# Narrower state rows, one matmul per spread in the first scan, and weight products computed in the front

## The diff under test

For the first scan the states go in two halves of 8. A half has 32 rows (4 chunks x 8 states), and the weights of B and C are repacked by GpSimd (`wparts`, four copies) so that a matmul yields the 32 rows four times. High, second and third bf16 parts then share one 128-row tile, as in the second scan. So B and C each take two projections and each spread is one matmul; the chain of cut, subtract, cut, subtract is done once for each half on VectorE (B) and GpSimd (C). `sel0` has 8 column blocks instead of 16 and is built by eight copies from `pick32`, which lies in the last table. The products of weights (`combine_pe`) move ahead of the first Mamba, in place of five filler matmuls there, their own three fillers go, and ScalarE copies them out before it starts on u.

```diff
         def mamba_in_pe(pe, s):
...
             pe.matmul(bank(MAMBA_BANK["dt"]), wdt[s], u[:], start=True, stop=True).then_inc(m["dt_ps"], 1)
+            if s == 0:
+                pe.wait_ge(const["wparts"], 2 * HALVES)
             for g in range(GROUPS[s]):
-                w = W[("l0_wB", "l0_wC")[g]] if s == 0 else W["l2_wBC"]
-                pe.matmul(bank(MAMBA_BANK["parts"][g]), w, u[:], start=True, stop=True).then_inc(m["parts_ps"], 1)
+                for h in range(SPLITS[s]):
+                    w = wparts[:, g, h, :] if s == 0 else W["l2_wBC"]
+                    ins = pe.matmul(psum[:, MAMBA_BANK["parts"][g], L * h:L * h + L], w, u[:], start=True, stop=True)
+                ins.then_inc(m["parts_ps"], 1)
 
         def spread(pe, s, which, n, out):
 
             if s == 0:
-                pe.matmul(out, sel0[0:64, n, :], split[0:64, which, :], start=True, stop=False)
-                return pe.matmul(out, sel0[:, n, :], rest[:, which, :], start=False, stop=True)
-            return pe.matmul(out, sel2[:, which * NS + n, :], split[:, 0, :], start=True, stop=True)
+                h, k = divmod(n, NS // HALVES)
+                return pe.matmul(out, sel0[:, k, :], split[:, which, h, :], start=True, stop=True)
+            return pe.matmul(out, sel2[:, which * NS + n, :], split[:, 0, 0, :], start=True, stop=True)
@@ gpsimd
             group_rsqrt_pool(pool, 0)
-            pool.wait_ge(loaded["early"], 16)
-            pool.tensor_tensor(sel0[:], W["pick16"].unsqueeze(2).to_broadcast([P, NS, P]),
-                               W["same_chunk"].unsqueeze(1).to_broadcast([P, NS, P]), ALU.mult).then_inc(const["sel0"], 1)
             pool.wait_ge(loaded["mid"], 16)
+            half = NS // HALVES
+            for g, w in enumerate((W["l0_wB"], W["l0_wC"])):
+                for h in range(HALVES):
+                    one = w[:, 0:CHUNKS * NS].rearrange("p (c k) -> p c k", c=CHUNKS)[:, :, half * h:half * h + half]
+                    pool.tensor_copy(wparts[:, g, h, :].rearrange("p (q c k) -> p q c k", q=P // 32, c=CHUNKS),
+                                     one.unsqueeze(1).to_broadcast([P, P // 32, CHUNKS, half])).then_inc(const["wparts"], 1)
             pool.tensor_scalar(diag_D[0][:], W["ident"], W["l0_D"], None, ALU.mult).then_inc(const["diag0"], 1)
-            split_c_pool(pool)
-            drive_pool(pool, 0)
+            pool.wait_ge(loaded["late"], 16)
+            for n in range(half):
+                ins = pool.tensor_copy(sel0[:, n, :].rearrange("p (c d) -> p c d", c=CHUNKS),
+                                       W["pick32"][:, n::half].unsqueeze(2).to_broadcast([P, CHUNKS, DI]))
+            ins.then_inc(const["sel0"], 1)
+            for k in range(HALVES):
+                split_c_pool(pool, k)
+                pool.wait_ge(MB["c_third"], k + 1)
+                drive_pool(pool, 0, k)
@@ tensor
             pe.matmul(bank(1, 64), W["mean64"], sq[:], start=True, stop=True).then_inc(LN["a"]["var"], 1)
-            keep_warm(pe, 5, 5)
+            combine_pe(pe)
             mamba_in_pe(pe, 0)
@@ mamba_scan_pe, combine_pe
             pe.matmul(bank(MAMBA_BANK["y"]), diag_D[s][:], u[:], start=True, stop=False)
             if s == 0:
-                combine_pe(pe)
+                pe.wait_ge(m["left"], HALVES)
                 pe.wait_ge(m["c_third"], 1)
             spread_group(pe, s, 1, 0, C_BANK[0])
...
             at = MAMBA_BANK["combined"]
-            pe.wait_ge(MB["v"], nth(0, "v", 1))
-            keep_warm(pe, at, 3)
+            pe.wait_ge(loaded["mid"], 16)
@@ scalar
             act.preload_act_table_set(SILU)
+            act.wait_ge(combined_ps, 1)
+            act.copy(combined[:], psum[:, MAMBA_BANK["combined"], 0:3 * 64 + P + 2]).then_inc(combined_sb, 1)
@@ split_dve
+            for h in range(SPLITS[s]):
+                part = psum[:, MAMBA_BANK["parts"][0], L * h:L * h + L]
+                dve.tensor_copy(split[:, 0, h, :], part).then_inc(m["high"], 1)
+                dve.wait_ge(m["high"], nth(s, "high", h + 1))
+                dve.tensor_tensor(left[64:P, 0, h, :], part[64:P], split[64:P, 0, h, :], ALU.subtract).then_inc(m["left"], 1)
+                dve.wait_ge(m["left"], nth(s, "left", h + 1))
+                dve.tensor_copy(split[64:P, 0, h, :], left[64:P, 0, h, :]).then_inc(m["second"], 1)
+                dve.wait_ge(m["second"], nth(s, "second", h + 1))
+                dve.tensor_tensor(split[96:P, 0, h, :], left[96:P, 0, h, :], split[96:P, 0, h, :], ALU.subtract).then_inc(m["third"], 1)
```

More of the change, by code:

```diff
@@ L38 @@
 POOL_GROUPS = (1, 3)
+HALVES = 2
 GN_EPS = LN_EPS = BN_EPS = 1e-5
@@ L125, in build @@
             sb(k, [P, L]) for k in ("u", "sz", "v_sb_dt", "abs_v", "e_v", "w_v", "ln_w", "line", "dt", "dtu", "y2"))
[L126 to L130, removed]
+        split = sb("split", [P, 2, HALVES, L], BF16)
+        left = sb("left", [P, 2, HALVES, L])
+        c_sb = sb("c_sb", [P, HALVES, L])
+        sel0 = sb("sel0", [P, NS // HALVES, P], BF16)
+        wparts = sb("wparts", [P, 2, HALVES, P])
         sel2 = sb("sel2", [P, 2 * NS, P], BF16)
@@ L181, in build @@
         GROUPS = {0: 2, 2: 1}
+        SPLITS = {0: HALVES, 2: 1}
         def sems(prefix, names):
@@ L187, in build @@
         stored = sem("stored")
-        const = sems("const", ("zeros", "eps", "neg_half", "xs", "decay", "wconv0", "wdt0", "sel0", "wconv2", "sel2",
+        const = sems("const", ("zeros", "eps", "neg_half", "xs", "decay", "wconv0", "wdt0", "wparts", "sel0", "wconv2", "sel2",
                                "side", "bias", "xpad", "push", "ones", "diag0", "diag2", "fc1_bias", "xsk", "bn"))
@@ L193, in build @@
         xs_ready = {s: sems(f"xs{s}", ("low", "high")) for s in (0, 2)}
-        MB_COUNTS = {**{k: 1 for k in ("gates", "sz", "conv", "u", "dt_ps", "abs", "exp", "ln", "v", "w", "line", "rounded", "high",
-                                       "dt", "dtu", "alog", "expA", "negA", "y2", "left", "second", "third", "c_copied",
-                                       "c_high", "c_left", "c_second", "c_third")},
+        MB_COUNTS = {**{k: 1 for k in ("gates", "sz", "conv", "u", "dt_ps", "abs", "exp", "ln", "v", "w", "line", "rounded",
+                                       "dt", "dtu", "alog", "expA", "negA", "y2", "c_copied", "c_high")},
+                     **{k: SPLITS[0] for k in ("high", "left", "second", "third", "c_left", "c_second", "c_third")},
                      "parts_ps": GROUPS[0],
@@ L218, in build @@
         GN_BANK = [7, 7, 7, 0]
-        MAMBA_BANK = {"conv": 2, "gates": 3, "dt": 7, "parts": (4, 5), "y": 6, "combined": 7}
+        MAMBA_BANK = {"conv": 2, "gates": 3, "dt": 7, "parts": (4, 5), "y": 6, "combined": 6}
         B_BANK, C_BANK = {0: 0, 1: 2, 2: 0, 3: 0}, {0: 4, 1: 2, 2: 4, 3: 2}
@@ L267, in group_rsqrt_pool, with split_c_pool, drive_pool @@
             pool.tensor_tensor(gn_rs[:], gn_var[:], neg_half[:], ALU.pow).then_inc(n["rs"], 1)
-        def split_c_pool(pool):
-            m = MB
+        def split_c_pool(pool, h):
+            m, third = MB, slice(96, P)
+            if h == 0:
+                pool.wait_ge(const["sel0"], 1)
+            else:
+                pool.wait_ge(m["pool_driven"], h)
             pool.wait_ge(m["c_copied"], 1)
             pool.wait_ge(m["c_high"], 1)
[L274 to L286, removed]
+            pool.tensor_tensor(left[64:P, 1, h, :], c_sb[64:P, h, :], split[64:P, 1, h, :], ALU.subtract).then_inc(m["c_left"], 1)
+            pool.wait_ge(m["c_left"], h + 1)
+            pool.tensor_copy(split[64:P, 1, h, :], left[64:P, 1, h, :]).then_inc(m["c_second"], 1)
+            pool.wait_ge(m["c_second"], h + 1)
+            pool.tensor_tensor(split[third, 1, h, :], left[third, 1, h, :], split[third, 1, h, :],
+                               ALU.subtract).then_inc(m["c_third"], 1)
+        def drive_pool(pool, s, k):
+            m, g = MB, POOL_GROUPS[k]
+            pool.wait_ge(m["dtu"], nth(s, "dtu", 1))
+            pool.wait_ge(m["b_copied"], nth(s, "b_copied", k + 1))
+            pool.tensor_tensor(state[g], dtu[:].unsqueeze(1).to_broadcast([P, PER, L]), b_copy[g][:],
+                               ALU.mult).then_inc(m["pool_driven"], 1)
         def entropy_pool(pool, k):
@@ L363, in _ @@
             group_rsqrt_pool(pool, 2)
-            drive_pool(pool, 2)
+            for k in range(len(POOL_GROUPS)):
+                drive_pool(pool, 2, k)
             group_rsqrt_pool(pool, 3)
@@ L393, in mamba_in_pe @@
                 pe.wait_ge(const["wdt0"], 1)
-                pe.wait_ge(loaded["mid"], 16)
             pe.matmul(bank(MAMBA_BANK["dt"]), wdt[s], u[:], start=True, stop=True).then_inc(m["dt_ps"], 1)
+            if s == 0:
+                pe.wait_ge(const["wparts"], 2 * HALVES)
             for g in range(GROUPS[s]):
-                w = W[("l0_wB", "l0_wC")[g]] if s == 0 else W["l2_wBC"]
```

(33 more changed lines are left out.)

## The program it belongs to

```python
x = x + L0(gn(x))     # layernorm, mamba on 4 chunks, layernorm, MLP, 1x1 conv, silu
x = x + L1(gn(x))     # attention with a top-k cut, 8 heads
x = x + L2(gn(x))     # mamba, 128 inner channels
x = x + L3(gn(x))     # squeeze-excite on a wavelet mean

def mamba(x, ...):                     # L0: 32 inner channels, 16 states per chunk
    xc, z = split(x @ W_in.T)
    xc = silu(causal_conv4(xc) + b_conv)
    x_dbl = xc @ W_xproj.T             # dt, B, C
    dt = softplus(x_dbl[..., :RK] @ W_dt.T + b_dt)
    h = exp(dt * A) * h + dt * B * xc  # scan over tokens, 16 states
    y = sum_n(h * C) + xc * D
    return (y * silu(z)) @ W_outp.T
```

## Where the time went without the edit

| what | value |
|---|---|
| measured, median of 3 | 171.22 us (169.54 to 174.33) |
| the profiled execution: span of its slowest core (core 4) | 168.0 us |
| spans of its 8 cores | 162.1 to 168.0 us |
| TensorE busy; VectorE busy | 132.0 us (79%); 106.2 us (63%) |
| spread matmuls of the first scan | 32 of the first kind, 12.2 us busy, and 32 of the second, 12.4 us |
| step from one spread matmul to the next in the chain, up to 21.2 us and after 21.5 us | 0.21 us; 0.33 us |
| state sums (line 416), both scans | 64 instructions, 20.6 us busy |
| granted clock, 16 to 21 us; 21 to 30; 30 to 40; 40 to 56 | 1.00; 0.51; 0.50; 0.63 |
| granted clock, 4 to 8 us; 8 to 12; 12 to 16 | 0.94; 0.50; 0.70 |
| landing of the tables: early, mid, late | 4.2, 7.0 and 11.2 us after issues at 1.35, 1.96 and 2.43 us |

### Profiler output for the unedited kernel

One profiled execution on the slowest core, in us unless ns is written; L12 is line 12 of the kernel. 1 busy time (PEld: TensorE's weight loads), 2 busy tenths in 40 slices (PEclk: granted clock), 3 DMA queues, 4 the chain that ended last, 5 costly groups with the idle time before them and its releaser, 6 DMA issues.

```text
span 168.0 us, 1666 instructions; the slowest of 8 cores (162.1 to 168.0 us)
## 1 busy us (share of the span) xinstructions
PE 132.0 (79%) x491; PEld 69.6 (41%) x491; DVE 106.2 (63%) x288; ACT 75.5 (45%) x174; POOL 38.7 (23%) x52
## 2 busy tenths in 40 slices
PE   6268699999999689889779749898998855396720
PEld 2013345433458243578222217734554433265410
DVE  2752627280990163079997999959933368999661
ACT  3015972009000375059999996132431099920000
POOL 1740081007999200500000820000000105600010
PEclk9857955555558956999855985559999999659995
DMA  5993000000000000000000000000000000000000
GB/s 134 248 291 85 0 0 0 4 0 0 0 0 2 0 0 0 2 4 0 0 0 0 0 0 2 0 0 2 4 2 0 0 0 0 2 4 0 0 0 16
DMA packets 762, 3.37 MB, mean 20 GB/s; under 512 B 112, under 2 KB 176, under 8 KB 624
## 3 DMA queue, kind: packets, MB, share of 16 engines
q1 hardware_dynamic: 752, 3.25, 7.1%
HBM read 3.19 MB, written 0.07 MB: 19 GB/s over the span
## 4 chain that ended last, share of the span: by engine, by line
PE 52%; DVE 18%; issue 14%; ACT 9%; POOL 2%; DVEq 2%; DMA 2%; POOLq 0%; ACTq 0%
PE psum L404 6%; PE psum L416 6%; PE psum L403 6%; PE psum L555 5%; PE psum L500 4%; PE psum L371 4%; DVE top L939 3%; DVE read_all L974 3%; PE psum L510 3%; PE psum L546 2%; PE psum L491 2%; DVE xhat L836 2%; ACT decay L682 2%; PE psum L486 2%; DMA table_first<-in_first 2%
## 5 line engine op out<-in xcount | busy, mean ns | idle before, releaser
L416 PE MATMUL psum<-read_all,table_mid 128*128 128x256 f32 x64 | 20.6, 477 | 6.2 <-DVE read_all L902 6.2
L371 PE MATMUL psum<-zeros 128*128 128x512 bf16 x57 | 20.3, 510 | 1.2 <-DVE zeros L1068 1.2
L895 DVE TENSOR_TENSOR_SCAN state_all<-decay,state_all 128x1024 f32<-128x1024 f32 x8 | 19.9, 2483 | 0.5 <-ACT decay L682 0.4
L416 PEld LDWEIGHTS psum<-read_all,table_mid 128*128 128x128 f32 x64 | 14.7, 243 | 9.6 <-DVE read_all L902 7.3
L728 ACT ACTIVATE above<-attn,neg_top 128x256 bf16<-128x256 f32 x42 | 18.6, 514 | 0.0
L510 PE MATMUL psum<-above,push 128*128 128x256 bf16 x42 | 12.8, 340 | 6.3 <-ACT above L728 5.2
L267 POOL TENSOR_TENSOR gn_rs<-gn_var,neg_half 64x1 f32<-64x1 f32 x4 | 2.2, 553 | 66.3 <-DVE gn_var L832 66.3
L939 DVE MAX8 top<-psum 128x8 f32<-128x256 f32 x42 | 15.2, 420 | 1.6 <-PE psum L510 1.4
L285 POOL TENSOR_TENSOR state_all<-dtu,b_copy 128x1024 f32<-128x1024 f32 x4 | 9.6, 2410 | 22.4 <-ACT b_copy L687 15.0
L403 PE MATMUL psum<-split,sel 64*128 64x256 bf16 x32 | 12.2, 381 | 1.4 <-DVE rest L849 1.4
L682 ACT ACTIVATE decay<-dt,negA 128x255 f32<-128x255 f32 x32 | 13.2, 497 | 0.0
(11 more groups left out here) (235 smaller groups left out, 222.3 us busy)
## 6 DMA issues: line engine op xcount, KB each, us to landing
table_late<-in_late SPq DMA_DIRECT2D x1, 1216.0 KB, 11.2
table_mid<-in_mid SPq DMA_DIRECT2D x1, 749.5 KB, 7.0
table_early<-in_early SPq DMA_DIRECT2D x1, 457.0 KB, 4.2
rows<-in_rows SPq DMA_DIRECT2D x1, 352.0 KB, 12.4
rows<-in_rows SPq DMA_DIRECT2D x1, 208.0 KB, 12.5
table_first<-in_first SPq DMA_DIRECT2D x1, 128.5 KB, 2.6
out<-out_sb SPq DMA_DIRECT2D x1, 64.0 KB, 2.0
```

The source lines that it names most:

```text
L371: pe.matmul(bank(k, P, 512), zeros[:, 0:P], zeros[:], start=True, stop=True)
L416: ins = pe.matmul(bank(MAMBA_BANK["y"]), W["ident"], read[g][:, j, :], start=False, stop=(g == NCH - 1 and j == PER - 1))
L895: dve.tensor_tensor_scan(flat, decay[g][:].rearrange("p j t -> p (j t)"), flat, 0.0, ALU.mult, ALU.add).then_inc(m["scanned"], 1)
```

## Expected

The prediction took TensorE as the bound of the first scan. From 171.2 us it took 2.3 us off for the front and 10.7 us for the scan, giving 158.2 us, range 155.2 to 162.5.

## Measured

Change in run time: -5.7%.

The changed kernel took 161.19 us (median of 5 runs, 160.69 to 162.44) against 171.3 us for the kernel before (median of 5, 169.54 to 174.35); the ratio is 0.9426 (95% interval 0.935 to 0.9502). Medians here are of all executions, while the ratios leave out those that fell into a slower state of the chip. In the profiled executions the slowest core's span went from 168.0 to 160.7 us and the range over the cores from 162.1-168.0 to 156.7-160.7 us.

The account below looks back on a forecast made before the run.

Parts of the forecast that it names:

- The scan: First scan, biased dt to y: TensorE is the bound; lighter TensorE work saves 10.7 us.
- 32 fewer matmuls at 0.33 us: First scan on TensorE: the change removes 32 spread matmuls, 10.5 us.
- products and fillers of 4.3 us: First scan on TensorE: weight products and fillers between B and C go, about 4.3 us, fillers 1.49 us of it.
- 25 us of work from 20.1 us: First scan: TensorE's remaining work at half clock, ending near 46 instead of 55.75 us, 10 us saved.
- The comparison with the second scan: Biased dt to y: 37.9 us in the first scan, 23.8 us in the second with one matmul per spread.
- The front: Start of the kernel: 2.3 us less, first convolution starting near 12.5 instead of 15.4 us.
- products and clock: Front: 3.2 us of weight products wait for the middle table; lower clock loses 0.5 to 1 us more.
- The late selector: Front: normalised input on VectorE no longer beside GpSimd's selector build, about 3.4 us less.
- The way to the other side: GpSimd's twelve small copies wait for the last table; selector and C 10 us or more late, 172 us; chance of slower 0.01.

## Afterwards

### Why the prediction was right in its total and where a step failed

**The main cause.** The kernel became faster because the spreads of the first scan (the matmuls that copy a row of B or C to the partitions of its chunk) no longer go back and forth between a 64-row and a 128-row matmul. In such pairs each matmul stepped 0.21 us at full clock and 0.33 at half; matmuls of 128 rows only step 0.11 and 0.21. With the two shapes put back into the changed kernel, 64 matmuls in all, it took 167.92 us; with 64 matmuls, all of 128 rows, 161.48 us. With the weight products and their fillers put back as well, it took 170.04 us, 0.9923 (0.9849 to 0.9998) of the kernel before. What stayed changed in that run, the halved cuts, the waits and the late selector, is therefore worth 1.5% at most in sum. On the slowest profiled core the stretch from the biased dt (VectorE's first operation behind the projection of dt) to y (the product that ends the first scan) took 27.2 us after the change, 34.0 with the two shapes back, 38.6 with the products back too, and 37.9 in the kernel before.

The extra 0.10 to 0.12 us of a step is about one weight load of 0.10 us. With two shapes in turn the loads start with their own matmul, with one shape a matmul ahead; that the step grows by just this is read from the rows and not shown by a run of its own. The Trainium skill says on the page TensorEngine Tiling (Array Packing), Key Properties, that a change of tiling mode, not only of the tile, drains TensorE. By that rule each change between 64 and 128 rows would cost; the doubled step at full clock agrees, though no trace here shows the drain itself.

**The scan: size right, reason partly wrong.** The prediction took TensorE as the bound from the biased dt to y and expected 10.7 us less there; the slowest cores show 37.90 and 27.24 us, 10.7 us less. It put this down to 32 fewer matmuls at 0.33 us and to products and fillers of 4.3 us. But the count is worth nothing once the shapes are alike: with each spread issued twice the stretch took 26.9 to 27.3 us, as in the changed kernel. And the products, put back alone, left it at 26.4 to 27.3 us. The two sums may not be added: after the change VectorE sets the length (9.90 of 10 us busy from 30 to 40 us), and either part alone fits under that length. That the stretch came out to a tenth of a microsecond is luck. The prediction left TensorE 25 us of work from 20.1 us, to end near 46 us. But of the 35.7 us up to 55.75 us its own terms take off 10.5 and 4.3, which leaves 20.9 us and an end near 41 us even at half clock (an estimate), well ahead of VectorE. The comparison with the second scan, which took 23.8 us with matmuls of one shape, was the better evidence. The 3.4 us between them are mainly the second cut of B (1.7 us), B's projection that comes later at the lower clock (VectorE waits 1.2 us for it) and operations ahead of dt that are slower beside GpSimd (0.78 instead of 0.42 us each for two of them).

**The clock decides who pays.** Before, three cores took 31 us for the stretch and the slowest 37.9; on the slowest the granted clock was 0.50, the level of 1.2 GHz, from 24 to 48 us while TensorE was never idle. With the two shapes put back, a core that stayed at 2.4 GHz took 26.8 us and one at 1.2 GHz from 28 to 48 us took 34.0 us. After the change all eight lie between 26.9 and 27.4 us, though the clock still falls to 0.50 on the way (on six of them from 32 to 36 us), since VectorE is the bound at either level (busy for 3.97 of those 4 us). As the time is that of the slowest core, the levelling is most of the gain: the quickest cores won 4 us in the scan, the slowest 10.7.

**The front: the step that failed.** The prediction read 3.84 us for the normalised input beside GpSimd's 3.60 us build of the selector, took 3.4 us off for it, and gave 1.1 us back for products and clock: 2.3 us less in all. The biased dt came 2.3 us later on the slowest core, and 0.2 us earlier in the median of the cores (18.52 against 18.72 us). The first convolution was to start near 12.5 us; it started at 15.76 us on the slowest core and at 12.8 to 15.2 us on the others. Three things were mis-sized:
- The step just behind the normalised input was held by something else. In program order ScalarE and VectorE compute the decay rates (negA) first, and these need the middle table. It was there at 8.6 to 10.8 us, last on the two cores that then were the slowest. So the square of the layer norm started at 11.19 us instead of 10.93 on the slowest cores, and at 9.5 instead of 11.2 in the median. With the decay rates moved behind the layer norm, the square started at 7.96 us and the kernel took 159.62 us.
- The late selector was worth 1.5 to 2 us, not 3.4. Before, VectorE reached the decay rates at 10.3 to 11.2 us, whichever of its operations the build had held; after, at 8.6 to 10.8 us. With the old build kept in the changed kernel, unused, the biased dt came 2.0 us later in the median, and the kernel took 162.84 us against 161.48 for the doubled spreads on the same chip.
- The products and the clock took it back: from the decay rates to the biased dt 7.6 to 8.4 us before and 9.4 us after on seven of the eight cores. On the slowest core the products end at 15.8 us where the input of the convolution was ready at 14.9. The clock was at 1.2 GHz there from 8 to 21 us, so that the convolution took 2.08 us instead of 1.10; and on all eight cores the two projections behind it took 1.22 us each instead of 0.70. With products and fillers at their old places this stretch took 7.4 us (median) and the kernel 159.38 us: this part of the change, products and fillers together, is a loss of about 2 us.

**The sum.** 13.0 us were predicted and 10.1 measured between the medians, 2.9 us less. The two profiled executions, from which the stretches are told, differ by 7.3 us. The scan gave its 10.7 us. The front, from which 2.3 us were expected, gave 0.2 us in the median of the cores and took 2.3 us on the slowest core profiled. From y to the end that core took 1.0 us longer as well, inside the 2 us by which the cores of one execution differ there. So the total lay in the range because the scan outweighs the front.

**The way to the other side.** The fear that the selector's late copies hold up the scan did not come true: eight copies took 1.96 us, ended at 18.0 us, and the first spread started at 23.7.

### What to carry to other kernels

Count a matmul by the step that the trace shows in its own neighbourhood: two shapes in turn took up to twice as long as one here (0.21 against 0.11 us), so look at row counts that alternate before at the number of matmuls. An operation that is slow in the front is worth its time only up to the next wait; look in the program of each engine for what it meets first, above all a load. When several parts relieve the same engine, test them one at a time and together: here the products were free in the scan as long as the spreads were light, and cost time again once the spreads had made TensorE the bound.

### What was not expected of the hardware

- The shapes in turn: 0.21 against 0.11 us per matmul at full clock, 0.33 against 0.21 at half.
- GpSimd and VectorE hold each other up for whole operations. The timeline of the kernel after, core 7:

```profile
38.75 2.41 DVE L921 TENSOR_TENSOR_SCAN state_all<-decay,state_all 128x1024 f32<-128x1024 f32 x1
...
39.00 2.17 POOL L334 TENSOR_SCALAR bn_t<-table_mid 64x1 f32<-64x1 f32 x1
```

  An operation on 64x1 elements took 2.17 us and ended with the scan; it took 0.24 us in the kernel before, when no scan ran. A scan took 3.25 us when GpSimd's product was already running and 2.28 when the scan began first. The Trainium skill states on the page SBUF — State Buffer, Who interferes with whom, that VectorE can meet GpSimd at a pair of ports that they share, with two inputs in SBUF or in a mode that uses two ports, that this pair is an exclusive lock, and that in a two-port mode the one that issues first has it for the whole instruction while the other blocks. These rows agree, and so does the normalised input of the kernel before: 3.84 us when the build of 3.60 us had started 0.06 us earlier, 0.40 us on cores where the build started later.
- TensorE, busy without a gap in the profile, stayed at the lower clock level for 24 us (core 4 before, 0.50 from 24 to 48 us), while three other cores with the same program were at 1.00 from 40 to 48 us. Why is open.
